# The causal mask of the self scores: added by VectorE instead of TensorE

## The diff under test

The step "mask" is gone, and with it the bfloat16 identity, the bfloat16 mask and their casts. In its place VectorE runs four instructions per self pair (two heads, two blocks of queries). Each adds the mask to the scores, multiplies by -1, writes the outcome back to PSUM, and gives the least value as one column of `row_max`. The mask now lies in SBUF as float32, 128 columns of zeros and then the 128x128 triangle, and its DMA goes straight there. Each query block has one maximum, so `row_max` has two parts instead of three, two transposes move them instead of four, and a copy takes the place of the reduction over two parts.

```diff
-                if kind == "s":
-                    put(t0 + pair + (0.15 if n < EARLY_MASKS else 0.3), "mask", kind, n, pair)
...
                             elif qt == 0:
-                                nc.tensor.matmul(side[:, s, 0:P], queries, k[part, i, 0:P], start=True, stop=False, skip_group_check=True)
+                                nc.tensor.matmul(side[:, s, 0:P], queries, k[part, i, 0:P], start=True, stop=True)
                             else:
-                                nc.tensor.matmul(side[:, s, P:3 * P], queries, k[part, i, :], start=False, stop=False, skip_group_check=True)
-                    if what == "c":
-                        last.then_inc(sem["scores"], 1)
-
-                if kind == "mask":
-                    if (n, i) == (0, 0):
-                        pe.wait_ge(consts_made, 1)
-                    for s in range(2):
-                        diagonal = side[:, s, :].rearrange("p (a b c) -> p a b c", a=2, b=2)[:, :, 0, :]
-                        last = nc.tensor.matmul(diagonal, ident_bf[:], causal[:].unsqueeze(1).broadcast_to([P, 2, P]),
-                                                start=False, stop=True, skip_group_check=True)
+                                last = nc.tensor.matmul(side[:, s, P:3 * P], queries, k[part, i, :], start=True, stop=True)
                     last.then_inc(sem["scores"], 1)
...
-                    for place, part in enumerate((0, 1) if what == "c" else (0, 1, 0, 2)):
-                        last = nc.tensor.transpose(bank[0:HEADS, place * P:(place + 1) * P], row_max[:, par, part, :], ident[:])
+                    for part in range(TT):
+                        last = nc.tensor.transpose(bank[0:HEADS, part * P:(part + 1) * P], row_max[:, par, part, :], ident[:])
...
-                if (kind, what) == ("scores", "c") or kind == "mask":
-                    parts = 2 if what == "c" else 3
+                if kind == "scores":
                     dve.wait_ge(sem["scores"], AFTER[step, "scores"])
-                    dst = row_max[:, STAGE[what, n] % 2, 0:parts, :].rearrange("p q (s t) -> p s q t", s=2)[:, :, :, i]
-                    src = sides[SIDE[("scores",) + step[1:]]][:, :, 0:512 if what == "c" else 3 * P].rearrange("p s (q k) -> p s q k", q=parts)
-                    nc.vector.tensor_reduce(dst, src, AX, ALU.max, negate=True).then_inc(sem["row_max"], 1)
+                    side, par = sides[SIDE[step]], STAGE[what, n] % 2
+                    if what == "c":
+                        dst = row_max[:, par, :, :].rearrange("p q (s t) -> p s q t", s=2)[:, :, :, i]
+                        last = nc.vector.tensor_reduce(dst, side[:].rearrange("p s (q k) -> p s q k", q=TT), AX, ALU.max, negate=True)
+                    else:
+                        if (n, i) == (0, 0):
+                            dve.wait_ge(arrived["mask"], 16)
+
+                        for s in range(2):
+                            for qt, keys in ((0, slice(0, P)), (1, slice(P, 3 * P))):
+                                last = nc.vector.tensor_tensor_reduce(side[:, s, keys], side[:, s, keys], causal[:, (1 - qt) * P:2 * P],
+                                                                      -1.0, 3.0e38, ALU.add, ALU.min,
+                                                                      row_max[:, par, qt, s * PAIRS + i:s * PAIRS + i + 1])
+                    last.then_inc(sem["row_max"], 1)
...
-                    if what == "c":
-                        nc.vector.tensor_copy(max_t[:], bank[0:HEADS, 0:SEQ]).then_inc(sem["drained"], 1)
-                    else:
-                        nc.vector.tensor_reduce(max_t[:], bank[0:HEADS, :].rearrange("p (a q) -> p q a", a=2), AX, ALU.min).then_inc(sem["drained"], 1)
+                    nc.vector.tensor_copy(max_t[:], bank[0:HEADS, 0:SEQ]).then_inc(sem["drained"], 1)
```

More of the change, by code:

```diff
@@ L31 @@
 LOTS = 8
-EARLY_MASKS = 3
 CASTS_AT = 6.4
@@ L144, in signals @@
         out["stacked_" + what[1] + BUFFER[what[0], n]] = 96
-    if kind == "mask" or (kind, what) == ("scores", "c"):
+    if kind == "scores":
         out["scores"] = out["row_max"] = 1
@@ L222 @@
         SIDE_USED[step] = next((other for other in reversed(SCORES) if SIDE[other] == SIDE[step]), None)
-def reduced(scores):
-    return ("mask",) + scores[1:] if scores[1] == "s" else scores
 def decoder_layer(nc, x, xt, ctxt, weights, w_gate_up, w_down, bias_qk, bias_vo, ident_in, mask_in, out):
@@ L243, in decoder_layer @@
         ident = sb("ident", [P, P])
-        ident_bf = sb("ident_bf", [P, P], bf16)
-        causal = sb("causal", [P, P], bf16)
+        causal = sb("causal", [P, 2 * P])
         b_qk = sb("b_qk", [P, 4])
@@ L262, in decoder_layer @@
         o_lo = sb("o_lo", [P, DK, SEQ], f32r)
-        row_max = sb("row_max", [P, 2, 3, HEADS])
+        row_max = sb("row_max", [P, 2, TT, HEADS])
         max_t = sb("max_t", [HEADS, SEQ], f32r)
@@ L280, in decoder_layer @@
         arrived = {name: stack.enter_context(nc.semaphore("arrived_" + name)) for name in lots}
-        consts_made = stack.enter_context(nc.semaphore("consts_made"))
         ones_set = stack.enter_context(nc.semaphore("ones_set"))
@@ L337, in _ @@
             sp.dma_start(b_qk[:], bias_qk).then_inc(arrived["small"], 16)
-            sp.dma_start(tanh[:, 0, 0:P], mask_in).then_inc(arrived["mask"], 16)
+            sp.dma_start(causal[:], mask_in).then_inc(arrived["mask"], 16)
             for w in WEIGHTS[3:]:
@@ L390, in _ @@
                 kind, what, n, i = step
-                if kind in ("scores", "mask", "exps"):
-                    side = sides[SIDE[("scores" if kind == "mask" else kind,) + step[1:]]]
+                if kind in ("scores", "exps"):
+                    side = sides[SIDE[step]]
                     used = SIDE_USED.get(step)
                     if used and used[0] == "scores":
-                        pe.wait_ge(sem["row_max"], AFTER[reduced(used), "row_max"])
+                        pe.wait_ge(sem["row_max"], AFTER[used, "row_max"])
                     if used and used[0] == "exps":
@@ L496, in _ @@
                 if kind == "maxima":
-                    pe.wait_ge(sem["row_max"], AFTER[reduced(("scores", what, n, PAIRS - 1)), "row_max"])
+                    pe.wait_ge(sem["row_max"], AFTER[("scores", what, n, PAIRS - 1), "row_max"])
                     par = STAGE[what, n] % 2
-                    for place, part in enumerate((0, 1) if what == "c" else (0, 1, 0, 2)):
-                        last = nc.tensor.transpose(bank[0:HEADS, place * P:(place + 1) * P], row_max[:, par, part, :], ident[:])
+                    for part in range(TT):
+                        last = nc.tensor.transpose(bank[0:HEADS, part * P:(part + 1) * P], row_max[:, par, part, :], ident[:])
                     last.then_inc(sem["made"], 1)
@@ L597, in _ @@
                         for m, (lot, src, _) in enumerate(FFN_LOTS):
-                            if m == len(FFN_LOTS) - 1:
-                                act.wait_ge(consts_made, 1)
                             nc.scalar.dma_start(lot.bitcast(i32), src).then_inc(arrived[f"ffn{m}"], 16)
@@ L638, in _ @@
                 kind, what, n, i = step
[L639 to L643, removed]
                 if kind == "prepare" and what in FIRST_WEIGHTS:
@@ L813, in _constants @@
     mask = np.where(row[None, :] > row[:, None], MASKED, 0.0).astype(np.float32)
-    return np.eye(P, dtype=np.float32), mask
+    return np.eye(P, dtype=np.float32), np.concatenate([np.zeros((P, P), np.float32), mask], 1)
 def kernel(**inputs):
```

## What the kernel has to compute

```
q, k, v = split((x @ w_qkv) per head)                 # 16 heads of 16 dimensions
scores  = einsum('...hqd,...hkd->...hqk', q, k) / sqrt(d_model)
scores  = where(causal, scores, -1e30)
attn    = softmax(scores)                             # subtracts each row's maximum
x       = layernorm(x + einsum(attn, v) @ w_o)
x       = layernorm(x + cross_attention(x, ctx))
return    layernorm(x + ffn(x))
```

## Where the time went without the edit

| | before |
|---|---|
| median of three runs | 910.77 us |
| the profiled execution | 911.84 us |
| its span in the trace | 909.9 us |
| TensorE busy | 783.7 us, 86% |
| VectorE busy | 567.7 us, 62% |
| ScalarE busy | 404.7 us, 44% |
| GpSimd busy | 382.2 us, 42% |
| mean granted TensorE clock | 0.933 |

### Profiler output for the unedited kernel

One profiled execution on the slowest core, in us unless ns is written; L12 is line 12 of the kernel. 1 busy time (PEld: TensorE's weight loads), 2 busy tenths in 40 slices (PEclk: granted clock), 3 DMA queues, 4 the chain that ended last, 5 costly groups with the idle time before them and its releaser, 6 DMA issues.

```text
span 909.9 us, 19045 instructions
## 1 busy us (share of the span) xinstructions
PE 783.7 (86%) x7648; PEld 624.7 (69%) x7648; DVE 567.7 (62%) x933; ACT 404.7 (44%) x617; POOL 382.2 (42%) x619
## 2 busy tenths in 40 slices
PE   3668777889999999899998989999989988878875
PEld 3534556567777777778787777777777867656765
DVE  1243446577777777667777777777775676666452
ACT  2113342555454545454545555454544453555320
POOL 3502423043535353535445453535343457213444
PEclk9565879899999999999999999999997999999997
DMA  8970365575666657274746555556655463350000
GB/s 184 212 99 2 77 91 77 81 107 71 96 83 102 87 79 110 49 117 60 118 72 109 76 97 77 90 83 104 85 80 74 60 106 58 60 60 3 12 12 24
DMA packets 72727, 73.80 MB, mean 81 GB/s; under 512 B 8192, under 2 KB 66368, under 8 KB 72640
## 3 DMA queue, kind: packets, MB, share of 16 engines
q1 hardware_dynamic: 70304, 68.63, 49.5%
q10 hardware_dynamic: 2336, 3.95, 2.1%
HBM read 17.43 MB, written 4.19 MB: 24 GB/s over the span
## 4 chain that ended last, share of the span: by engine, by line
PE 62%; DVE 16%; POOL 8%; DMA 5%; ACT 4%; issue 4%; SPq 2%; POOLq 0%; DVEq 0%; ACTq 0%
PE general L386 15%; PE general L538 10%; PE summed L491 9%; DVE row_max L681 9%; PE general L548 6%; PE logit L473 4%; PE score L446 4%; PE score L459 4%; PE score L448 3%; PE general L507 2%; PE score L450 2%; DMA stack_ks<-p_lo 2%; ACT probs L619 2%; POOL rows L798 2%; POOL t_lo_ctx L763 1%
## 5 line engine op out<-in xcount | busy, mean ns | idle before, releaser
L681 DVE TENSOR_REDUCE row_max<-score 128x4 f32<-128x1024 f32 (+1 forms) x251 | 274.1, 1092 | 172.3 <-PE score L459 106.9
L619 ACT ACTIVATE probs<-logit 128x768 f32<-128x768 f32 (+1 forms) x250 | 229.1, 916 | 190.8 <-PE logit L473 189.1
L778 POOL TENSOR_SCALAR_AFFINE_SELECT probs<-probs 128x512 f32<-128x512 f32 x128 | 81.7, 643 | 187.3 <-ACT probs L619 187.2
L538 PE MATMUL general<-t_hi_x,gate_up 128*128 128x256 f32 x384 | 97.7, 293 | 2.6 <-DVE t_lo_x L655 2.1
L538 PE MATMUL general<-t_lo_x,gate_up 128*128 128x256 f32 x384 | 93.4, 282 | 0.0
L612 ACT COPY o_un<-summed 128x256 f32<-128x256 f32 x128 | 47.8, 373 | 92.5 <-PE summed L491 91.1
L538 PEld LDWEIGHTS general<-t_hi_x,gate_up 128*128 128x128 f32 x384 | 73.5, 191 | 4.6 <-DVE t_lo_x L655 2.3
L386 PE MATMUL general<-t_hi_x,w_hi 128*128 128x256 f32 x192 | 61.9, 322 | 16.5 <-POOL t_lo_x L763 13.4
L448 PE MATMUL score<-stack_ks,stack_qs 48*128 48x128 f32 x230 | 39.3, 339 | 40.7 <-DVE row_max L681 31.3
L538 PEld LDWEIGHTS general<-t_lo_x,gate_up 128*128 128x128 f32 x384 | 73.7, 192 | 0.0
L491 PE MATMUL summed<-probs,values_c 128*32 128x256 f32 x960 | 64.0, 385 | 8.4 <-ACT probs L619 8.4
(11 more groups left out here) (129 smaller groups left out, 1910.0 us busy)
## 6 DMA issues: line engine op xcount, KB each, us to landing
stack_qs<-p_hi SPq DMA_DIRECT2D x66, 128.0 KB, 4.2
stack_ks<-p_hi SPq DMA_DIRECT2D x66, 128.0 KB, 4.2
stack_qc<-p_hi SPq DMA_DIRECT2D x60, 128.0 KB, 4.2
stack_kc<-p_hi SPq DMA_DIRECT2D x60, 128.0 KB, 4.2
stack_qs<-p_lo SPq DMA_DIRECT2D x34, 128.0 KB, 4.9
stack_ks<-p_lo SPq DMA_DIRECT2D x34, 128.0 KB, 5.1
rows<-x_dram SPq DMA_DIRECT2D x16, 256.0 KB, 5.3
y_dram<-rows SPq DMA_DIRECT2D x16, 256.0 KB, 2.2
```

The source lines that it names most:

```text
L538: last = nc.tensor.matmul(two(bank)[:, c, :], gate_up[:, int(kind == "up"), k, h * P:(h + 1) * P], part[:, k, :], start=(k == 0 and part i ...
L619: nc.scalar.activation(probs[:, PAIR_AT[step], :, 0:width], sides[SIDE[step]][:, :, 0:width], ACT.Exp, scale=CROSS_SCALE if what == "c" el ...
L681: nc.vector.tensor_reduce(dst, src, AX, ALU.max, negate=True).then_inc(sem["row_max"], 1)
L778: nc.gpsimd.affine_select(out=blocks, in_=blocks, compare_op=ALU.is_ge, fill=0.0, base=0, pattern=[[0, 2], [0, 2], [1, P]], channel_multip ...
```

## Measured

The kernel now needs 3.6% more time.

The change made the kernel slower. It takes 944.37 us (median of four runs, 937.03 to 949.02) against 911.27 us before, a ratio of 1.0355 with a 95% interval of 1.0278 to 1.0432, so about 33 us more. The profiled execution took 940.94 us, its span is 939.0 us.

What follows compares the result with a forecast made beforehand. The prediction took TensorE to bound the stage around the self scores. Mask removal saves 29 us, longer queueing behind the maxima takes back 11, leaving about 18 us of gain: 893 us, range 874 to 930.

Steps and rivals of the forecast that it cites:

- The earlier start: VectorE's self reduction, no longer waiting for exponent matmuls and mask, starts about 0.5 us earlier, paying 0.5 us of its added time.
- The allowance of 11 us: Projections and splits queue longer behind the maxima on VectorE, taking back 11 of the 29 us saved on TensorE.
- TensorE's saving: Two mask matmuls per pair leave TensorE's list: 0.23 us per pair, 29 us over 128 pairs.
- VectorE's price: Four VectorE instructions replace one 958 ns reduction per self pair: 1.6 us estimated, 0.6 us more per pair, 80 us busy time.
- The rival it named: Costlier accumulators make 2.2 us per pair; VectorE needs 28 us in a 26 us stretch, ending near 930 us; slower: chance 0.24.

## Afterwards

### Why the prediction was wrong

It expected 893 us, in a range of 874 to 930 us, and faster with a chance of 0.66. The kernel took 944 us.

- **The main cause, which the prediction did not have:** the change moved VectorE's self reductions (the work that gives the maxima of the self scores) ahead of other work in VectorE's fixed list, 13 times ahead of the subtraction that makes the low part of the attention output. In the slot looked at, VectorE then stood idle for 1.7 us, waiting for scores, while that subtraction could have run; the output projection on TensorE waited 1.87 us; and from 0.9 us after it began the granted clock was 0.50 (1.2 GHz). The stretch from the seventh to the eighth self scores of a sequence lasts 4.1 us with the old order, 6.0 us where only the wait is added, and 7.6 us where the clock falls too, as it did in eight of ten sequences. With the order put back and nothing else, the changed kernel took 901.1 us instead of 944.4 us. With those 13 subtractions alone moved behind the reduction, the kernel before took 944.3 us instead of 911.6 us.
- **The step that failed** is "The earlier start pays for 0.5 us of it, ... but projections and splits queue longer behind the maxima; I let that take back 11 of the 29 us". It treated the earlier start as a pure gain and the queueing as a matter of VectorE's load. But a reduction that is entitled to start earlier also stands earlier in an in-order list, and everything it passes has to wait for its input, not just for its duration. The allowance of 11 us met 43 us of loss by order, on top of the 15 us below.
- **TensorE's saving** was put at 0.23 us per pair, 29 us. It was right in kind and nearly in size: 0.23 us shows in the slots where TensorE is the bound (0.56 to 0.33 us from the exponent matmuls to the next work), and with the mask simply left out the kernel before took 886.4 us, 25 us less.
- **VectorE's price** was put at 1.6 us per pair against 0.96 us. It measured 1.37 us: the accumulator reads, 142 ns each, overlap the main instructions. On the path the four instructions took back 15 us of the 25 (901.1 us with them in the old order, 886.4 us with no mask and one reduction). The allowance of 11 us was near to that, and without the change of order the forecast of 893 us would have missed by 8 us, but that is in part luck. The 11 us stood for projections and splits that queue behind the maxima, and 0.5 us of the price was to be paid by the earlier start. In fact TensorE waited longer for the maxima themselves: 46.5 us with the four instructions in the old order, 32.9 us with no mask and one reduction, while its waits for the low part of the attention output were 9.7 and 9.3 us. A stretch with that wait, from the first to the second self scores of a sequence, lasted 2.06 us before, 2.13 us with the four instructions, and 1.72 us with no mask and one reduction.
- **The rival it named**, 2.2 us per pair and VectorE full, did not happen: in the stretch of 26 us that answers to 440 to 466 us before, VectorE had 18.5 us of work. The kernel was slower for another reason than the one given. By the rival's own figures, 28 us in place of 26 us in each of 16 sequences, it would have ended near 943 us and not near 930; that the measured 944 us is close to this is chance.
- **What stays open:** 26 other entries that also fell behind a reduction cost the rest, about 8 us (909.5 us with only the 13 subtractions put back, 901.1 us with all 39). Which of them was not separated. By the mean clocks of all executions (0.918 and 0.9215) the lower clock explains at most 4 of the 8 us.

### What to carry to other kernels

Where engines walk fixed lists, a change that moves an operation to another step also moves its place in the list: compare the order of every engine's list before and after, and for each entry that is passed ask what the entry now in front waits for. An operation that is short but waits for a late input blocks everything behind it for the wait, not for its length. And cost a change like this in two runs, the new work in the old order and the old work in the new order; here the first was 10 us faster than before and the second 33 us slower.

### What was not expected of the hardware

- An add, negate and least value with accumulator on 128 x 256 float32 from PSUM took 466 ns and on 128 x 128 315 ns, against 425 ns for a plain two-input operation of 256 columns; the read of the accumulator is a record of its own with 142 ns, but the next main instruction starts at the same time as the read, so that the next pair of records began 0.38 us (256 columns) or 0.25 us (128 columns) later.
- A wait of 1.87 us in an otherwise busy TensorE was followed by a granted clock of 0.50 (470.7 to 474.0 us) in the changed kernel, and so were eight of ten waits of this kind. After nearly the same wait in the kernel before with the order swapped (1.74 us) the clock stayed at 1.00, and it fell in three of ten: that run's mean clock is 0.926 over 939.9 us, so 139 us at 1.2 GHz, where the changed kernel has 161 us. A fall made the slot 1.5 to 1.6 us longer. What decides whether it comes was not tried.
